# Conditioned residual kernel: h in four column groups, rows of x four to a partition, other load queues

## The chip, the core and the metric

The kernel runs on one core of one Trainium2 chip. The metric is the device time of one execution in microseconds; smaller is better. All arrays are fp32 in DRAM. The engines are TensorE (PE; its weight loads are PEld), VectorE (DVE), ScalarE (ACT), GpSimd (POOL) and SyncE (SP, which here only issues DMAs). TensorE takes `fp32r` operands (fp32 bits, one pass) or `fp32` operands, for which the profile records two matmul instructions and two weight loads for each matmul of the program.

## The reference

For each of 16 batches, x is 512 tokens by 512 channels and `cond` has 256 numbers.

```
U     = (mu @ W_dec + b_dec).reshape(B, 513, 30)      # low-rank factors from the condition
param = einsum('bik,kj->bij', U, V)                   # V: 30 x 512
x1    = x + (x @ param[:, :512] + param[:, 512])      # layer 0, a residual

styles = w @ (affine_w * gain).T + affine_b           # layer 1, again a residual
dcoefs = rsqrt(sum((weight * styles)**2, axis=2) + 1e-08)
y      = ((x1 * styles) @ weight.T) * dcoefs
out    = x1 + clip(y + bias, -256, 256)
```

Since `param` has rank 30, x @ param is computed as h = x @ U (30 numbers a token), then h @ V.

## The kernel before

**Precision.** A product of full precision is made from `fp32r` operands split in a high and a low part. Layer 1's product takes three matmuls a block: `xm_hi` with `w_hi`, `xm_hi` with `w_lo`, `xm_lo` with `w_hi`. For h, x transposed is split by ACT (`split_xt`, into `xt_hi`) and DVE (`split_xt`, into `xt_lo`), and U by ACT (`prepare`, three copies) and DVE (`u_low`, the low part) into the four groups of 32 columns of `u_stat`. So one matmul of 128 columns gives four groups of h in `h_ps`. ACT and DVE turn them (`stack_h`) into `h_stack`: two groups of h's high part, one of its low part, and the product with U's low part in the last. `v_stat` holds V's high and low parts to match.

**A batch in the steady state** (`step` of each engine, in a hardware loop over turns of two batches, two more unrolled at its end). PE's order for the batch at hand and the next one is: `main_tile` 0 (12 matmuls of 512 columns, with `rank_tile` 2 and 3 in it), `transpose_x` of the next batch (16 transposes into `xt_ps`), `main_tile` 1, `product_h` of the next batch (8 matmuls of 512 columns), `main_tile` 2, `add_rank` (4 matmuls that add h @ V to `xt_ps`, transposed), `rank_tile` 0 and 1 (h @ V by tokens), `main_tile` 3. ACT evicts: `split_xt` 4, `stack_h` 1, `split_x1` 4, `prepare` 2. DVE makes x1, scales y by `dcoefs` (`scale_y`), clips, and makes the low parts. POOL adds the bias and the residual (`add_bias`, `finish`). SP loads `x_in`, loads a row of `d_all`, and stores the result.

Each engine works strictly in the order of its code and waits on semaphores. An engine's order is written by hand.

**The opening.** W_dec (15,360 KB) comes in eight chunks by SP (`load_dec`), three buffers, and `make_u` turns a chunk into U by batches: matmuls with 32 stationary columns in four column groups of the array (`tile_position=(0, 32*t)`), 510 moving columns each. Between the chunks PE does the first batch's layer-1 product and the squares' sum for `dcoefs`. After the last chunk come the transposes of U, `u_all` (DVE), the first two `product_h`, `add_rank` and the first mixed tiles, where POOL makes the first x1. On SP's queue the loads of V (four times) and of `bdec_last` (the last bias, three times 30 elements of 4 bytes) stand between chunk 0 and chunk 1.

x, the result and `affine_w` are laid out with row t*128+p on partition p: four separate rows of 2 KB (1 KB for `affine_w`) to a partition.

Of the kernel before, what the change touches and what calls it, by code (L numbers as in the profile page):

```python
# [28 lines left out]
def build(nc, x, cond, w_dec, b_dec, v_mat, weight, bias, affine_w, affine_b, out):  # L29
# [4 lines left out]
    GR = P // 4  # L34
    CLAMP = 256.0
# [9 lines left out]
    U_BANKS = -(-K // KB)  # L45
    NT = TT
# [7 lines left out]
    with ctx:  # L54
# [20 lines left out]
        bdec_last = sb("bdec_last", [P, 1])  # L75
        u_all = sb("u_all", [P, B, CT, GR])
        u_stat = [sb(f"u_stat{n}", [P, CT, 4, GR], fp32r) for n in range(2)]
# [7 lines left out]
        style_sq = sb("style_sq", [P, CT, B])  # L85
        newton = sb("newton", [B, C])
        d_rows = sb("d_rows", [B, C])
# [4 lines left out]
        var, inv = bias_all[0:B, :], d_all[1][0:B, :]  # L92
# [4 lines left out]
        xt_hi = sb("xt_hi", [P, CT, S], fp32r)  # L97
        xt_lo = sb("xt_lo", [P, CT, S], fp32r)
# [14 lines left out]
        early_hi, early_lo = xm_hi[1], xm_lo[1]  # L113
# [64 lines left out]
        x_v = x.rearrange("b (t p) c -> b p t c", p=P)  # L178
        out_v = out.rearrange("b (t p) c -> b p t c", p=P)
# [18 lines left out]
        def _(eng):  # L198
# [10 lines left out]
            eng.dma_start(affine_rows, affine_w.rearrange("(t p) m -> p t m", p=P)).then_inc(affine_loaded, 16)  # L209
# [22 lines left out]
            eng.wait_ge(d_stored, 16)  # L232
# [43 lines left out]
        def _(eng):  # L276
# [3 lines left out]


# [18 lines left out]
            def split_xt(turn, half, tiles=range(CT), hi=xt_hi):  # L300
                b = 2 * turn + half
                for c in tiles:

                    eng.wait_ge(xt_done, CT * b + c + 1)
                    eng.activation(hi[:, c, :], xt_ps[:, c, :], ACT.Identity).then_inc(xt_hi_done, 1)  # L305

            def stack_h(turn, half, nth=None, stack=h_stack[:, :], bank=h_ps):
# [3 lines left out]
                eng.wait_ge(tab_ready, nth + 1)  # L311
# [12 lines left out]
            def prepare(turn, half):  # L324


                b = 2 * turn + half
                eng.activation(u_stat[half][:, :, 0:3, :],
                               u_all[:, b, :, :].unsqueeze(2).broadcast_to([P, CT, 3, GR]), ACT.Identity)\
                    .then_inc(u_hi_done, 1)  # L330
                eng.activation(tab[half][:, :], tab_all[:, b, :], ACT.Identity).then_inc(tab_ready, 1)
# [43 lines left out]
            split_xt(0, 1, range(2), early_hi)  # L375
# [3 lines left out]
            split_xt(0, 1, range(2, CT), early_hi)  # L379
# [19 lines left out]
            def step(turn, half, seen, last=False):  # L399
# [3 lines left out]
                split_xt(*nxt)  # L403
# [10 lines left out]
        def _(eng):  # L414
# [13 lines left out]
            eng.tensor_tensor(style_sq[:, :, :], s_view, s_view, ALU.mult).then_inc(setup_dve, 1)  # L428

            def split_xt(turn, half, tiles=range(CT), hi=xt_hi, lo=xt_lo):  # L430
                b = 2 * turn + half
                for c in tiles:

                    eng.wait_ge(xt_hi_done, CT * b + c + 1)
                    eng.tensor_tensor(lo[:, c, :], xt_ps[:, c, :], hi[:, c, :].bitcast(fp32),  # L435
                                      ALU.subtract).then_inc(xt_lo_done, 1)

            def stack_h(turn, half, nth=None, stack=h_stack, bank=h_ps):
# [3 lines left out]
                lo = slice(2 * GR, 3 * GR)  # L442
                eng.wait_ge(h_hi_done, nth + 1)
                eng.scalar_tensor_tensor(stack[lo, :], bank[lo, :], tab[half][lo, U0:U0 + 1],  # L444
                                         stack[lo, :].bitcast(fp32), ALU.add, ALU.subtract)\
                    .then_inc(h_stacked, 1)
# [561 lines left out]
```

## Time and profile before

| | us |
|---|---|
| median of three runs | 333.42 |
| lowest and highest run | 331.62, 333.56 |
| the profiled execution, whole | 331.55 |
| its span, first to last instruction | 329.6 |

| engine | busy us | share of the span | instructions |
|---|---|---|---|
| PE | 305.3 | 93% | 1521 |
| PEld | 239.1 | 73% | 1521 |
| DVE | 236.1 | 72% | 388 |
| POOL | 167.0 | 51% | 140 |
| ACT | 111.2 | 34% | 213 |

The profiled execution lasted 1.95 us more than its span, for what lies around the first and the last instruction. Busy shares are means over an opening of some 88 us, in which the DMA engines are full, and a steady state of 14 batches. What a change is worth is read in each of the two by itself.

### The profile page before, as it was taken

How to read it: one execution, taken by the hardware profiler on the slowest of the kernel's cores; microseconds unless marked ns; L12 is line 12 of the kernel's file. 1: busy time of each engine (PE TensorE's matmuls, PEld its weight loads, DVE VectorE, ACT ScalarE, POOL GpSimd, SP SyncE). 2: the span in 40 equal slices, each digit the busy share in tenths (PEclk: the TensorE clock that was granted, in tenths of full speed). 3: DMA queues.
4: the chain of work that ended last, by engine and by line, in shares of the span. 5: the costliest groups of instructions: out<-in, count | busy, mean ns of one | idle time of the engine just before them, and what ended most of it. 6: DMA issues, size and time to landing. Idle time of an engine off the chain costs nothing.

```text
span 329.6 us, 4694 instructions
## 1 busy us (share of the span) xinstructions
PE 305.3 (93%) x1521; PEld 239.1 (73%) x1521; DVE 236.1 (72%) x388; ACT 111.2 (34%) x213; POOL 167.0 (51%) x140
## 2 busy tenths in 40 slices
PE   1869998788899999999999999999999999999992
PEld 1734554656677888888788888888888888888881
DVE  0329500999689988777778787878787878787886
ACT  1626412364042333333333333333333333332300
POOL 4000000759637675757474747474747474747440
PEclk9979999999799999999999999999999999999998
DMA  6999999510513535344434353435353635262133
GB/s 177 391 314 389 386 393 366 212 35 1 195 60 111 189 129 162 129 154 127 156 129 153 126 157 127 158 121 166 114 173 107 179 102 184 92 196 87 73 136 118
DMA packets 30236, 55.82 MB, mean 169 GB/s; under 512 B 2167, under 2 KB 11147, under 8 KB 30227
## 3 DMA queue, kind: packets, MB, share of 16 engines
q1 hardware_dynamic: 29947, 55.67, 49.8%
q10 hardware_dynamic: 280, 0.03, 0.2%
q8 instruction: 5, 0.08, 0.1%
q14 instruction: 4, 0.03, 0.0%
HBM read 38.89 MB, written 16.81 MB: 169 GB/s over the span
## 4 chain that ended last, share of the span: by engine, by line
PE 81%; DMA 8%; DVE 6%; issue 1%; POOL 1%; SPq 1%; ACT 1%; DVEq 0%
PE y_ps L829 16%; PE y_ps L831 16%; PE y_ps L830 16%; PE h_ps L797 8%; PE xt_ps L779 8%; DMA dec<-in_L_cond_W_dec_dram 8%; PE xt_ps L806 4%; PE y_ps L743 3%; PE h_ps L814 2%; PE r_ps L814 2%; DVE y L604 1%; PE r_ps L847 1%; PE xt_ps L829 1%; PE xt_ps L830 1%; PE xt_ps L831 1%
## 5 line engine op out<-in xcount | busy, mean ns | idle before, releaser
L683 POOL TENSOR_TENSOR y<-y,bias_all 128x512 f32<-128x512 f32 x60 | 77.9, 1300 | 90.4 <-DVE y L485 90.4
L829 PE MATMUL y_ps<-w_hi,xm_hi 128*128 128x512 f32 x236 | 95.2, 403 | 3.1 <-DVE y L485 2.2
L831 PE MATMUL y_ps<-w_hi,xm_lo 128*128 128x512 f32 x236 | 93.8, 397 | 0.0
L830 PE MATMUL y_ps<-w_lo,xm_hi 128*128 128x512 f32 x236 | 93.7, 397 | 0.0
L690 POOL TENSOR_TENSOR x<-x,y 128x512 f32<-128x512 f32 x60 | 77.9, 1300 | 0.4 <-DVE y L491 0.4
L829 PEld LDWEIGHTS y_ps<-w_hi,xm_hi 128*128 128x128 f32 x236 | 44.7, 189 | 14.7 <-DVE y L485 2.6
L305 ACT ACTIVATE xt_hi<-xt_ps 128x512 fp32r<-128x512 f32 x60 | 31.2, 604 | 67.3 <-PE xt_ps L779 67.2
L831 PEld LDWEIGHTS y_ps<-w_hi,xm_lo 128*128 128x128 f32 x236 | 44.7, 189 | 10.7
L830 PEld LDWEIGHTS y_ps<-w_lo,xm_hi 128*128 128x128 f32 x236 | 44.7, 189 | 9.8
L485 DVE TENSOR_TENSOR y<-y_ps,d_all 128x512 f32<-128x512 f32 x59 | 40.2, 682 | 10.4 <-PE y_ps L831 10.3
L321 ACT ACTIVATE xm_hi<-xt_ps,tab 128x512 fp32r<-128x512 f32 x60 | 36.5, 688 | 32.4 <-PE xt_ps L806 32.4
L453 DVE SCALAR_TENSOR_TENSOR xm_lo<-xt_ps,tab,xm_hi 128x512 fp32r<-128x512 f32 x60 | 41.2, 744 | 3.4 <-ACT xm_hi L321 3.4
L435 DVE TENSOR_TENSOR xt_lo<-xt_ps,xt_hi 128x512 fp32r<-128x512 f32 x60 | 37.2, 675 | 7.0 <-ACT xt_hi L305 7.0
L491 DVE TENSOR_SCALAR y<-y 128x512 f32<-128x512 f32 x60 | 36.1, 604 | 0.8 <-POOL y L683 0.4
L707 POOL TENSOR_TENSOR y<-y,d_all 128x512 f32<-128x512 f32 x4 | 5.0, 1276 | 51.9 <-DMA d_all<-d_dram 51.9
L313 ACT ACTIVATE h_stack<-h_ps,tab 128x512 fp32r<-128x512 f32 x14 | 9.6, 688 | 61.4 <-PE h_ps L797 61.4
L779 PE MATMUL xt_ps<-ident,x_in 128*128 128x128 f32 x240 | 28.8, 273 | 0.0
L779 PEld LDWEIGHTS xt_ps<-ident,x_in 128*128 128x128 f32 x240 | 27.1, 141 | 2.0
L444 DVE SCALAR_TENSOR_TENSOR h_stack<-h_ps,tab,h_stack 32x512 fp32r<-32x512 f32 x14 | 10.5, 748 | 24.8 <-ACT h_stack L313 24.8
L472 DVE TENSOR_TENSOR x<-r_ps,x_in 128x512 f32<-128x512 f32 x30 | 20.5, 685 | 6.6 <-PE r_ps L814 6.6
L472 DVE TENSOR_TENSOR x<-h_ps,x_in 128x512 f32<-128x512 f32 x30 | 20.5, 685 | 3.2 <-PE h_ps L814 3.2
L797 PE MATMUL h_ps<-xt_hi,u_stat 128*128 128x512 f32 x56 | 22.2, 397 | 0.0
(132 smaller groups left out, 313.1 us busy)
## 6 DMA issues: line engine op xcount, KB each, us to landing
x_in<-in_x_dram SPq DMA_DIRECT2D x15, 1024.0 KB, 7.6
out_dram<-x SPq DMA_DIRECT2D x15, 1024.0 KB, 5.1
dec<-in_L_cond_W_dec_dram SPq DMA_DIRECT2D x14, 1020.0 KB, 12.4
d_all<-d_dram SPq DMA_DIRECT2D x16, 256.0 KB, 3.2
dec<-in_L_cond_W_dec_dram SPq DMA_DIRECT2D x2, 540.0 KB, 9.8
x_in<-in_L_cond_weight_dram SPq DMA_DIRECT2D x1, 1024.0 KB, 8.3
x<-in_x_dram SPq DMA_DIRECT2D x1, 1024.0 KB, 10.5
out_dram<-x SPq DMA_DIRECT2D x3, 256.0 KB, 2.0
```

The source lines that it names most:

```text
L321: eng.activation(xm_hi[half][:, c, :], xt_ps[:, c, :], ACT.Identity, scale=tab[half][:, S0 + c:S0 + c + 1]).then_inc(xm_hi_done, 1)
L435: eng.tensor_tensor(lo[:, c, :], xt_ps[:, c, :], hi[:, c, :].bitcast(fp32), ALU.subtract).then_inc(xt_lo_done, 1)
L453: eng.scalar_tensor_tensor(xm_lo[half][:, c, :], xt_ps[:, c, :], tab[half][:, S0 + c:S0 + c + 1], xm_hi[half][:, c, :].bitcast(fp32), ALU. ...
L472: eng.tensor_tensor(x1[half][:, t, :], rank_ps[t % 2][:, :], x_in[half][:, t, :], ALU.add)\
L485: eng.tensor_tensor(y[:, t, :], y_ps[t % 2][:, :], d_all[half][:, :], ALU.mult)\
L683: eng.tensor_tensor(y[:, t, :], y[:, t, :], bias_all[:, :], ALU.add).then_inc(biased, 1)
L690: eng.tensor_tensor(x1[half][:, t, :], x1[half][:, t, :], y[:, t, :], ALU.add).then_inc(out_ready, 1)
L779: last = eng.matmul(xt_ps[:, c, t * P:(t + 1) * P], (source or x_in[half])[:, t, c * P:(c + 1) * P], ident[:, :], is_transpose=True, start ...
L797: last = eng.matmul(bank[:, :], u_c, parts[part][:, c, :], start=c == 0 and part == 0, stop=c == CT - 1 and part == 1)
L829: eng.matmul(bank, xm_hi[half][:, c, toks], w_hi[:, c, :], start=c == 0, stop=False)
L830: eng.matmul(bank, xm_hi[half][:, c, toks], w_lo[:, c, :], start=False, stop=False)
L831: last = eng.matmul(bank, xm_lo[half][:, c, toks], w_hi[:, c, :], start=False, stop=c == CT - 1)
```

## The change

1. **h.** `product_h` no longer takes split operands. ACT keeps x transposed as plain fp32 (`keep_xt`, into `xt`, two buffers) and U as plain fp32 (`u_now`). For each of the four blocks c, four fp32 matmuls of 32 stationary and 128 moving columns go to the four column groups, one for each tile of tokens. DVE's `split_xt` and `u_low` are gone.
2. **The stack.** `stack_h` now gathers the four quarters: ACT four times 32x128 and a copy of 32x512, DVE four times 32x128. The stack has 96 rows instead of 128, so `add_rank` and `rank_tile` contract over 96.
3. **Place.** In the loop, `product_h` stands in the middle of `main_tile` 1 (after its second block of three matmuls), no longer behind it. DVE's `stack_h` stands before `scale_y` 1.
4. **Layout.** Row 4*p+t of x, result and `affine_w` lies on partition p: 8 KB (4 KB) in one piece.
5. **Opening.** V and the last bias are loaded from ACT's queue, the bias as four rows of 30 on one partition, added by a small matmul with `ones`. The style sums run in four column groups, so that `dcoefs` is worked out on 128x128 instead of 16x512 and stored by four DMAs. `transpose_x(0, 0)` stands before `make_u(0)`.

```
-        x_v = x.rearrange("b (t p) c -> b p t c", p=P)
-        out_v = out.rearrange("b (t p) c -> b p t c", p=P)
+        x_v = x.rearrange("b (p t) c -> b p t c", p=P)
+        out_v = out.rearrange("b (p t) c -> b p t c", p=P)
...
-            eng.dma_start(affine_rows, affine_w.rearrange("(t p) m -> p t m", p=P)).then_inc(affine_loaded, 16)
+            eng.dma_start(affine_rows, affine_w.rearrange("(p t) m -> p t m", p=P)).then_inc(affine_loaded, 16)
...
+            eng.wait_ge(zeroed, 1)
+            for g in range(LAST_GROUPS):
+                eng.dma_start(bdec_last[:, g, 0:K], b_dec[C * K:(C + 1) * K].rearrange("(a k) -> a k", a=1))\
+                    .then_inc(bdec_last_loaded, 16)
...
-                eng.activation(stack, bank[:, :], ACT.Identity, bias=tab[half][:, U0:U0 + 1])\
-                    .then_inc(h_hi_done, 1)
+                for g in range(4):
+                    quarter, toks = slice(g * GR, (g + 1) * GR), slice(g * P, (g + 1) * P)
+                    eng.activation(stack[0:GR, toks], bank[quarter, 0:P], ACT.Identity,
+                                   bias=tab[half][quarter, U0:U0 + 1]).then_inc(h_hi_done, 1)
+                eng.wait_ge(h_hi_done, 4 * (nth + 1))
+                eng.activation(stack[GR:2 * GR, :], stack[0:GR, :].bitcast(fp32), ACT.Identity).then_inc(h_copied, 1)
...
                 for c in range(CT):
-                    u_c = u_stat[half][:, c, :, :].rearrange("p g k -> p (g k)")
-                    for part, parted in enumerate((xt_hi_done, xt_lo_done)):
-
-                        eng.wait_ge(parted, CT * b + c + 1)
-                        last = eng.matmul(bank[:, :], u_c, parts[part][:, c, :], start=c == 0 and part == 0,
-                                          stop=c == CT - 1 and part == 1)
+
+                    eng.wait_ge(xt_kept, CT * b + c + 1)
+                    for g in range(4):
+                        last = eng.matmul(bank[g * GR:(g + 1) * GR, 0:P], u_now[half][:, c, :],
+                                          xt[half][:, c, g * P:(g + 1) * P], start=c == 0, stop=c == CT - 1,
+                                          tile_position=(0, g * GR))
...
-                main_tile(turn, half, 1, seen)
-                if not last:
-                    product_h(*nxt, seen + 1)
+                main_tile(turn, half, 1, seen,
+                          between=lambda c: product_h(*nxt, seen + 1) if c == 1 and not last else None)
```

PE's order in the loop body, from `rank_tile` 3 to `add_rank`. Before (L779 transposes, L829 to L831 the main tiles, L797 `product_h`, L806 `add_rank`):

```order
L779 MATMUL xt_ps<-ident,x_in 128x128 x16
L829 MATMUL y_ps<-w_hi,xm_hi 128x512
L830 MATMUL y_ps<-w_lo,xm_hi 128x512
L831 MATMUL y_ps<-w_hi,xm_lo 128x512
...
L796 REGISTER_ALU
L797 MATMUL h_ps<-xt_hi,u_stat 128x512
L797 MATMUL h_ps<-xt_lo,u_stat 128x512
...
L829 MATMUL y_ps<-w_hi,xm_hi 128x512
L830 MATMUL y_ps<-w_lo,xm_hi 128x512
L831 MATMUL y_ps<-w_hi,xm_lo 128x512
L806 MATMUL xt_ps<-h_stack,v_stat 128x512 x4
```

and with the change (there L752 is the transpose, L804 to L806 the main tiles, L769 `product_h`, L780 `add_rank`):

```order
L752 MATMUL xt_ps<-ident,x_in 128x128 x16
L804 MATMUL y_ps<-w_hi,xm_hi 128x512
L805 MATMUL y_ps<-w_lo,xm_hi 128x512
L806 MATMUL y_ps<-w_hi,xm_lo 128x512
...
L767 REGISTER_ALU
L769 MATMUL h_ps<-xt,u_now 32x128 x4
L767 REGISTER_ALU
L769 MATMUL h_ps<-xt,u_now 32x128 x4
...
L780 MATMUL xt_ps<-h_stack,v_stat 128x512 x4
```

Twelve matmuls of a main tile stood between the transposes and `product_h`; now it is six. The eight wide matmuls became sixteen narrow ones, and 18 main-tile matmuls instead of 12 lie between them and `add_rank`.

DVE's order in the opening, between the last sums of U and the first x1 split (L539 `u_all`, L435 `split_xt`, L462 `u_low`, L444 `stack_h`), before:

```order
L539 TENSOR_TENSOR u_all<-y_ps,bdec_col 128x2x4x16
L435 TENSOR_TENSOR xm_lo<-xt_ps,xm_hi 128x512
L462 TENSOR_TENSOR u_stat<-u_all,u_stat 128x4x32
L435 TENSOR_TENSOR xm_lo<-xt_ps,xm_hi 128x512 x2
L462 TENSOR_TENSOR u_stat<-u_all,u_stat 128x4x32
L553 TENSOR_TENSOR x_1<-h_ps,d_all 128x512
L444 SCALAR_TENSOR_TENSOR h_stack<-r_ps,tab,h_stack 32x512
```

and with the change (L523 `u_all`, L438 `stack_h`):

```order
L523 TENSOR_TENSOR u_all<-y_ps,bdec_col 128x2x4x16
L531 TENSOR_TENSOR x_1<-h_ps,d_all 128x512
L438 SCALAR_TENSOR_TENSOR h_stack<-r_ps,tab,h_stack 32x128 x4
```

Five operations between the last part of U and the first stack are gone from DVE, and the stack itself is in four pieces.

## Rows read from the trace of the kernel before

**Rows 1.** Chain that ended last: start us, us, what (one batch, of 14)
```profile
148.29 1.75 PE xt_ps L779 x16
...
152.81 1.86 PE h_ps L797 x8
```

**Rows 2.** Busy us of each engine (xinstructions) in one batch, granted clock, DMA share, GB/s
```profile
148.12:164.77 16.65, 16.65 (x81) 13.72 (x80) 12.97 (x22) 5.68 (x11) 10.19 (x9) 1.00 0.44 142
```

**Rows 3.** PE in order of time: start us, us, around one `make_u` (L743)
```profile
37.83 0.40 PE L831 MATMUL xt_ps<-w_hi,xm_lo 128*128 128x512 f32 x1
38.16 1.92 PE L743 MATMUL y_ps<-dec,cond_t 128*32 128x510 f32 x16
40.01 0.50 PE L829 MATMUL xt_ps<-w_hi,xm_hi 128*128 128x512 f32 x1
40.35 0.39 PE L830 MATMUL xt_ps<-w_lo,xm_hi 128*128 128x512 f32 x1
```

**Rows 4.** PE weight loads in order of time, inside another `make_u`
```profile
28.55 0.13 PEld L743 LDWEIGHTS y_ps<-dec,cond_t 128*32 128x32 f32 x4 [0.30 <-issue]
28.98 0.13 PEld L743 LDWEIGHTS y_ps<-dec,cond_t 128*32 128x32 f32 x4 [0.30 <-issue]
```

**Rows 5.** PE, ACT and DVE in order of time in one batch
```profile
148.13 1.91 PE L779 MATMUL xt_ps<-ident,x_in 128*128 128x128 f32 x16
149.79 0.48 PE L829 MATMUL y_ps<-w_hi,xm_hi 128*128 128x512 f32 x1
...
148.76 2.07 ACT L305 ACTIVATE xt_hi<-xt_ps 128x512 fp32r<-128x512 f32 x4 [4.73 <-PE xt_ps L779]
...
150.10 2.47 DVE L435 TENSOR_TENSOR xt_lo<-xt_ps,xt_hi 128x512 fp32r<-128x512 f32 x4
...
155.49 0.75 DVE L444 SCALAR_TENSOR_TENSOR h_stack<-h_ps,tab,h_stack 32x512 fp32r<-32x512 f32 x1 [1.81 <-ACT h_stack L313]
```

**Rows 6.** Groups by shape: xcount, busy us, mean ns, idle before
```profile
L363 ACT ACTIVATE vt_hi<-r_ps,tab_all 128x128 fp32r<-128x128 f32 x4 | 1.1, 368 | 1.8 <-PE r_ps L866 1.8
L529 DVE SCALAR_TENSOR_TENSOR vt_lo<-r_ps,tab_all,vt_hi 128x128 fp32r<-128x128 f32 x4 | 1.1, 344 | 0.3 <-ACT vt_hi L363 0.3
L357 ACT ACTIVATE v_stat<-v_raw 128x512 fp32r<-128x512 f32 x1 | 0.6, 615 | 0.0
```

**Rows 7.** Register instructions of PE's sequencer, lines L772 and L788, 145 to 150 us
```profile
L772 PEldq FUSED_REGOPS  x1: 37/37/37, 145.8 to 145.8; - x1
L788 PEldq FUSED_REGOPS  x1: 37/37/37, 149.2 to 149.2; - x1
```

**Rows 8.** Stretches of the opening, columns as in rows 2
```profile
3.00:6.00 3.00, 0.00 (x0) 0.00 (x0) 0.00 (x0) 1.54 (x3) 1.05 (x2) 1.00 0.76 174
16.50:19.50 3.00, 0.03 (x5) 0.00 (x1) 0.00 (x0) 0.00 (x0) 0.00 (x0) 1.00 1.09 213
45.00:48.00 3.00, 3.00 (x16) 2.18 (x20) 0.00 (x0) 0.58 (x1) 0.00 (x0) 1.00 1.05 391
80.00:90.00 10.00, 7.84 (x28) 5.95 (x27) 8.13 (x14) 0.71 (x2) 7.34 (x6) 0.83 0.40 134
```

**Rows 9.** Chain that ended last, from the last chunk of W_dec to the first mixed tile
```profile
55.87 0.71 PE y_ps L743 x8
...
62.82 0.53 ACT u_stat L328
63.38 1.32 DVE u_stat L462
...
65.22 0.67 DVE xm_lo L435
65.89 1.35 DVE u_stat L462
67.29 2.13 PE y_ps L797 x8
```

**Rows 10.** Waits: engine, what waited <- for whom: us in total, times, longest
```profile
PE y_ps L829 <- DVE y L485: 2.2, 1, 2.2
```

More of the change, by code:

```diff
@@ L34, in build @@
     GR = P // 4
+    RANKS = 3 * GR
     CLAMP = 256.0
@@ L74, in build @@
         bdec_col = sb("bdec_col", [P, CT, K])
-        bdec_last = sb("bdec_last", [P, 1])
+        bdec_last = sb("bdec_last", [1, 4, GR])
+        ones = sb("ones", [1, B])
         u_all = sb("u_all", [P, B, CT, GR])
-        u_stat = [sb(f"u_stat{n}", [P, CT, 4, GR], fp32r) for n in range(2)]
+        u_now = [sb(f"u_now{n}", [P, CT, GR]) for n in range(2)]
         v_raw = sb("v_raw", [P, C])
@@ L327, in prepare @@
                 b = 2 * turn + half
[L328 to L331, printed above, removed]
+                eng.activation(u_now[half][:, :, :], u_all[:, b, :, :], ACT.Identity)
+                eng.activation(tab[half][:, :], tab_all[:, b, :], ACT.Identity).then_inc(u_ready, 1)
             def keep_rows(q):
@@ L427, in _ @@
             eng.wait_ge(setup_dve, 5)
[L428 to L436, printed above, removed]
+            eng.wait_ge(zeroed, 5)
+            eng.tensor_tensor(style_sq[:, :, 0:B], s_view, s_view, ALU.mult).then_inc(setup_dve, 1)
             def stack_h(turn, half, nth=None, stack=h_stack, bank=h_ps):
                 nth = 2 * turn + half if nth is None else nth
[L442 to L446, printed above, removed]
+                for g in range(4):
+                    quarter, toks = slice(g * GR, (g + 1) * GR), slice(g * P, (g + 1) * P)
+                    eng.wait_ge(h_hi_done, 4 * nth + g + 1)
+                    last = eng.scalar_tensor_tensor(stack[2 * GR:3 * GR, toks], bank[quarter, 0:P],
+                                                    tab[half][quarter, U0:U0 + 1], stack[0:GR, toks].bitcast(fp32),
+                                                    ALU.add, ALU.subtract)
+                last.then_inc(h_stacked, 1)
             def split_x1(turn, half, tiles=range(CT)):
@@ L645, in step @@
                     scale_y(turn, half, 3, seen)
-                if not (isinstance(turn, int) and turn == B // 2 - 1):
-                    u_low(turn + 1, half)
                 if last:
@@ L837, in main_tile @@
                     between(CT - 1)
[L840 removed]
             eng.wait_ge(setup_act, 11)
             transpose_x(0, 0, first_x)
+            make_u(0)
             eng.wait_ge(setup_dve, 6)
             for c in range(CT):
[L847 removed]
+                for g in range(4):
+                    last = eng.matmul(r_ps[g * BG:(g + 1) * BG, 0:P], style_sq[:, c, :], w_sq[:, c, g * P:(g + 1) * P],
+                                      start=c == 0, stop=c == CT - 1, tile_position=(0, g * BG))
             last.then_inc(setup_pe, 1)
```

121 lines of the change are left out of this document (51 added, 70 removed).

## The prediction

> **What bounds the kernel now.** I read the chain of waits first, because the busy shares are means over two very different stages. In the steady state the chain consists of nothing but PE pieces, and in each batch they repeat: 1.75 us of transposes, 1.86 us of `product_h` [rows 1], and the tiles between them. Then I cut a batch out of the steady state by windows: PE is busy for 16.65 of 16.65 us at the full clock, DVE for 13.0, POOL for 10.2, ACT for 5.7 [rows 2]. So in 14 batches PE has no gap, and a microsecond taken from PE is a microsecond of the kernel as long as nobody else becomes late. Second, the opening: the DMA engines are full (share 1.0 and more) until the last chunk of W_dec has landed, where PE starts at 55.87 us [rows 8, 9]; from there a chain runs through ACT, DVE and PE to the first mixed tile, and PE's last long wait is one of 2.2 us for DVE's `scale_y` [rows 10]. The close, where DVE finishes the last batch, is untouched but for addresses.
>
> **`product_h` on PE.** The eight wide matmuls (1.86 us) go. The new ones have no row of their own, but `make_u` is their pattern: fp32, 32 stationary columns, four column groups. There, the four weight loads of a round start together, and the rounds follow each other after 0.43 us [rows 4]. A round streams 510 columns, so 0.84 ns a column, and 128 columns take 0.107 us. The transposes, also fp32 with 128 moving columns, take 1.75 / 16 = 0.109 us each [rows 1]. I take 0.11 us for a round. Four blocks times two records of an fp32 matmul make eight rounds: 0.88 us.
>
> The change of the array's shape costs more. From the last wide matmul before a `make_u` to the second after it, 40.35 - 37.83 = 2.52 us pass [rows 3]. Four rounds of 0.43 us and two wide matmuls of 0.233 us (1.86 / 8) account for 2.19, so going there and back costs 0.33 us. The new `product_h` interrupts a main tile and pays it in full: 0.88 + 0.33 = 1.21 us instead of 1.86, which saves 0.65 us a batch. Fourteen batches lie in the PE-bound stage: **-9.1 us**. The Trainium skill says the same as a warning (TensorEngine Tiling (Array Packing), Key Properties: changing the tiling mode drains TensorE). The trace agrees, and prices it at 0.33 us. Without the rule the sum would be 4.6 us (14 x 0.33) better; the rows of `make_u` include the drain, so mine holds it.
>
> **Is its input there?** ACT's four evictions end at 148.76 + 2.07 = 150.83 us, and PE, which leaves the transposes at 149.79, reaches the moved `product_h` six matmuls (1.4 us) later, at 151.2 [rows 5]. So the last quarter of x is ready 0.4 us early, and it is needed only 0.66 us into the product. DVE's part, which ended at 152.57 [rows 5] and would have been late here, is gone. Free, but thin.
>
> **The stack.** No row shows ACT or DVE on 32x128. The nearest are 128x128: ACT 0.368, DVE 0.344 us; ACT's copy of 32x512 is bounded by 128x512 at 0.615 [rows 6]. Below, one piece can't be under a third of that, above it may cost as much as a whole old stack (0.75) [rows 5]. I take 4 x 0.37 + 0.62 = 2.1 us on ACT, DVE ending with it. It must be done within 18 main-tile matmuls, 4.2 us. Hidden; with pieces at 0.75 us it would take 3.6, still hidden. On DVE 2.5 + 0.28 + 0.75 us go and 1.4 come: its 13 us fall to 11. ACT goes from 5.7 to 7. Neither bounds 16.0 us. Queued behind `stack_h` on DVE is `scale_y` 1, for which PE's `main_tile` 3 waits, some 5 us later.
>
> **The opening.** Two stretches of the DMA stream are slow: 174 GB/s at 3 to 6 us, with `affine_w` in 1 KB pieces, and 213 at 16.5 to 19.5 us, behind V and the 4-byte pieces of the last bias, against 391 when W_dec alone flows [rows 8]. They lose 1.7 and 1.4 us. Nothing says that other pieces of the same bytes lose nothing: the gain is between 0 and 3.1 us. I take half of the first and half of the second, **-1.5 us** for the last chunk's landing. PE, which was nearly level with the stream, gains more than that (transposes moved into a wait, style sums in a quarter of the columns, DVE's reciprocal on a quarter of the elements), so the stream is what is left. These edits are worth nothing by themselves as long as it is the bound; if the stream gained 3 us, they would be needed.
>
> Behind the last chunk the chain loses DVE's two low parts of U (1.32 and 1.35 us) and a split of 0.67 [rows 9]. From `u_all`'s end (62.8) to the first `add_rank` (67.29 + 2.13 = 69.42) it took 6.6 us. New: `u_now` and `tab` 0.5, two evictions of x 1.1, the end of the first product 0.4, its stack 2.1, and nearly nothing else, since the second product runs meanwhile: 4.1 to 4.5 us. That is -2.2 us at `add_rank`. But the second stack, five pieces instead of one on ACT, stands in front of the later x1 splits and gives 0.8 to 1.4 back. I take **-1.2 us**. POOL idled in front of its first x1 until ACT handed it a rank tile, so it follows.
>
> **The clock.** At 80 to 90 us the mean granted clock was 0.83 [rows 8], that is a stretch at 1.2 instead of 2.4 GHz, which cost 10 x 0.17 = 1.7 us; PE had stood still for the 2.2 us of [rows 10] just before. That wait stays (PE waits for DVE, and DVE for POOL's x1), so I leave the loss in; it is good for 1.7 us either way.
>
> **Sum.** -9.1 - 1.5 - 1.2 = -11.8 us against the profiled execution's own time, 331.55: 319.8. Its three companions without a profile had a median of 333.42, 1.9 above; I name **320.5**, 12.9 below that median.
>
> **Rivals.**
>
> *A. PE is not fed fast enough; the gain of `product_h` is halved or gone.* A batch now needs 48 + 4 + 4 + 16 + 32 = 104 matmul records instead of 80, each with a load, and 64 of these instructions fall into 0.88 us: one in 14 ns. For: no row shows more than one record in 0.109 us over a longer stretch [rows 1]. Against: the loads of a round start together [rows 4], and the sequencer runs ahead: its register instruction behind tile 1, L788, ran at 149.2 us, when PE still had 5 transposes and 12 matmuls before it [rows 5, 7]. So 17 records (34 instructions) can wait ready in the queue, and about 30 must be issued while the product runs. At r ns each the product takes 30 x r, and it is hurt when r is over 29; at r = 40 the saving falls to 0.3 us a batch, 4.6 in all: 325 us. Chance 0.22.
>
> *B. The same mechanism, but on the other side: slower.* Between L772 and L788 the sequencer issued 56 instructions in 3.4 us, 61 ns each [rows 7]. If that is its pace and not just the full queue's, the moved product takes 30 x 0.061 + 0.1 (register instructions) + 0.33 = 2.3 us, 0.4 more than before: +5.9 us; and the two products of the opening, 128 instructions in a row, give back 2 us there. Result 331.5 + 5.9 - 2.7 + 2 = 337. It decides from r = 48 ns on, where 30 x r + 0.43 is 1.86. Against it: a lead of 17 records in the middle of a full stretch looks like the length of a queue rather than like a pace that just kept up. Chance 0.06. The Trainium skill (TensorE: Matmul & The Clock Gate, Wait — 56ns, not 53.3ns?) gives about 62 ns per MATMUL when the sequencer decodes it in software, and about 25 ns as the floor otherwise; the first is this rival, and the trace's 61 ns may be it or a coincidence.
>
> *C. The opening doesn't move.* The stream loses to V from ACT's queue what it lost to it from SP's, and the longer stacks take back the rest: 331.55 - 9.1 = 322.5, or 324 against the median. Chance 0.15, inside my range.
>
> *D. More than I say:* both slow stretches go in full and the clock doesn't fall. 319.8 - 1.6 - 1.7 = 316.5. Chance 0.12.
>
> **The numbers.** The forecast has 0.45, C and D lie beside it, A and B above. To leave out no more than 2 in 10 the range runs from D's 316 to somewhat above A: 316 to 328. A measurement here tells a change of about 1% (3.3 us) from none. Faster by over 1% are the forecast, C, D and nearly all of A: 0.91. A's far end is within 1%: 0.04. Slower: 0.05.
>
> **What would show it.** A batch in the steady state takes 16.0 us and PE stays busy throughout. Eight rounds of `product_h` lie 0.11 us apart; the wide matmul behind them begins some 0.2 us late. With A or B the rounds of the third and fourth block lie further apart than those of the first. ACT's last eviction ends before PE asks for it; if PE waits there, the new place is too early. The last chunk lands near 54.3 us, and the steady state begins near 85 us. I am wrong if the period is over 16.3 us, or if `add_rank` waits for the stack.

## The result and the profile after

The changed kernel takes 334.45 us (median of 20 runs, 333.00 to 337.14), the kernel before 332.76 (20 runs beside them, 331.62 to 334.63). The ratio is 1.005, 95% interval 1.003 to 1.007: no change that counts, where the prediction named 320.5 us and a range of 316 to 328. All 14 us of the error have to be found. The profiled execution lasted 337.05 us (span 334.9), so it lies 2.6 above its median, and some of what it shows of the opening is its own.

From the page of the changed kernel, parts 1 and 5 (group, xcount | busy us, mean ns | idle before it and who ended that):

```profile
PE 303.6 (91%) x1931; PEld 227.4 (68%) x1931; DVE 232.8 (69%) x356; ACT 130.8 (39%) x277; POOL 166.7 (50%) x142
...
L478 DVE TENSOR_SCALAR y<-y 128x512 f32<-128x512 f32 x60 | 71.9, 1200 | 39.2 <-POOL y L656 39.2
...
L313 ACT ACTIVATE h_stack<-h_ps,tab 32x128 fp32r<-32x128 f32 x56 | 20.2, 361 | 32.6 <-PE h_ps L769 31.5
...
L438 DVE SCALAR_TENSOR_TENSOR h_stack<-h_ps,tab,h_stack 32x128 fp32r<-32x128 f32 x56 | 19.5, 348 | 2.4 <-ACT h_stack L313 1.3
```

One batch of the changed kernel by windows, columns as in rows 2:

```profile
149.61:166.46 16.85, 16.51 (x106) 12.76 (x104) 13.76 (x21) 6.86 (x15) 10.13 (x8) 1.00 0.39 140
```

Against [rows 2]: a batch takes 16.85 us instead of 16.65, and PE now has gaps in it. DVE, which has lost four subtractions, is not at 11 us but at 13.76. The first group says why: `clip`, which the change doesn't touch (`y <- y`, both in SBUF), takes 1200 ns on average. In the page of the kernel before the same operation reads:

```profile
L491 DVE TENSOR_SCALAR y<-y 128x512 f32<-128x512 f32 x60 | 36.1, 604 | 0.8 <-POOL y L683 0.4
```

DVE and then POOL in order of time, the same batch of the changed kernel (L459 `make_x1`, L478 `clip`, L472 `scale_y`, L438 `stack_h`, L448 `split_x1`; L656 `add_bias`, L663 `finish`):

```profile
150.34 0.67 DVE L459 TENSOR_TENSOR x<-h_ps,x_in 128x512 f32<-128x512 f32 x1
151.21 1.50 DVE L478 TENSOR_SCALAR y<-y 128x512 f32<-128x512 f32 x1 [0.20 <-POOL y L656]
152.63 0.68 DVE L472 TENSOR_TENSOR y<-y_ps,d_all 128x512 f32<-128x512 f32 x1
154.70 1.50 DVE L478 TENSOR_SCALAR y<-y 128x512 f32<-128x512 f32 x1 [1.39 <-POOL y L656]
156.24 1.44 DVE L438 SCALAR_TENSOR_TENSOR h_stack<-h_ps,tab,h_stack 32x128 fp32r<-32x128 f32 x4
157.70 0.69 DVE L472 TENSOR_TENSOR y<-y_ps,d_all 128x512 f32<-128x512 f32 x1
159.80 1.51 DVE L478 TENSOR_SCALAR y<-y 128x512 f32<-128x512 f32 x1 [1.40 <-POOL y L656]
161.22 0.68 DVE L472 TENSOR_TENSOR y<-y_ps,d_all 128x512 f32<-128x512 f32 x1
161.83 2.71 DVE L448 SCALAR_TENSOR_TENSOR xm_lo<-xt_ps,tab,xm_hi 128x512 fp32r<-128x512 f32 x4
...
165.66 0.41 DVE L478 TENSOR_SCALAR y<-y 128x512 f32<-128x512 f32 x1
```
```profile
149.90 1.28 POOL L656 TENSOR_TENSOR y<-y,bias_all 128x512 f32<-128x512 f32 x1 [2.23 <-DVE y L472]
151.14 1.29 POOL L663 TENSOR_TENSOR x<-x,y 128x512 f32<-128x512 f32 x1
153.39 1.28 POOL L656 TENSOR_TENSOR y<-y,bias_all 128x512 f32<-128x512 f32 x1 [0.97 <-DVE y L472]
154.63 1.29 POOL L663 TENSOR_TENSOR x<-x,y 128x512 f32<-128x512 f32 x1
158.47 1.29 POOL L656 TENSOR_TENSOR y<-y,bias_all 128x512 f32<-128x512 f32 x1 [2.55 <-DVE y L472]
159.72 1.29 POOL L663 TENSOR_TENSOR x<-x,y 128x512 f32<-128x512 f32 x1
```

`add_bias` ends, and both engines start at once: POOL `finish` of the tile before, DVE `clip`, 0.07 us behind it. Three times a batch `clip` lasts 1.50 us, until POOL is through; the fourth, with POOL idle, lasts 0.41. `make_x1`, which has one operand in PSUM, keeps its 0.67 beside POOL's `add_bias` (150.34). So `clip` is held: its record is longer than when it runs alone, and it lasts as long as POOL's does. Behind the holds everything of the batch shifts: `scale_y` 0 at 3.0 us behind the transposes instead of 1.4 (149.50 in the kernel before), `split_x1` at 12.2 instead of 10.3 (158.46 there), and PE ends up waiting for `xm_lo` and for x1. The waits of PE and PEld:

```profile
PE y_ps L804 <- DVE xm_lo L448: 3.3, 9, 1.4
...
PEld r_ps L788 <- DVE x L459: 7.9, 13, 0.7
```

And the chain that ended last, which was nothing but PE in [rows 1], now goes by POOL's `finish` with long stretches of "issue" between:

```profile
151.14 1.29 POOL x L663
152.43 0.93 issue
...
154.63 1.29 POOL x L663
155.92 2.52 issue
```

It doesn't show the hold as a wait: a held operation counts as busy. The mean duration of one operation, against itself before, shows it. With its three waits for `add_bias` (0.20, 1.39 and 1.40) DVE's 13.76 us of work come to 16.75 of the 16.85: its column is full, with the holds and these waits in it.

**By stages**, from the first transposes of the steady state: they start at 79.30 us instead of 78.00; from there to the last ones 221.94 us instead of 219.95; from there to the end 33.66 instead of 31.65. All three are longer in the profiled execution, where 9.1 us were to be won in the middle. (In the close a clip of 1.50 us at 319.71 stands ahead of `scale_y` 0 once more, and PE waits 0.44 us for that `scale_y`.)

**The kernel before showed it too.** Its DVE and POOL rows near the end, not looked at for the prediction:

```profile
316.67 1.35 DVE L604 TENSOR_TENSOR y<-y,bias_all 128x512 f32<-128x512 f32 x1
...
319.85 0.69 DVE L604 TENSOR_TENSOR y<-y,bias_all 128x512 f32<-128x512 f32 x1
```
```profile
316.18 1.29 POOL L690 TENSOR_TENSOR x<-x,y 128x512 f32<-128x512 f32 x1 [0.43 <-DVE y L491]
```

The same operation takes 1.35 us beside POOL and 0.69 alone. In its loop the clips beside POOL took 0.59 to 0.64 and those alone 0.41 to 0.43; they were short because something else lay over POOL's addition, and `clip` came when that was nearly or quite done. It was something different at each of the three places:

```profile
148.93 0.64 DVE L491 TENSOR_SCALAR y<-y 128x512 f32<-128x512 f32 x1
152.49 0.59 DVE L491 TENSOR_SCALAR y<-y 128x512 f32<-128x512 f32 x1
156.27 0.43 DVE L491 TENSOR_SCALAR y<-y 128x512 f32<-128x512 f32 x1
```
```profile
148.01 1.29 POOL L690 TENSOR_TENSOR x<-x,y 128x512 f32<-128x512 f32 x1
151.50 1.30 POOL L690 TENSOR_TENSOR x<-x,y 128x512 f32<-128x512 f32 x1
155.01 1.29 POOL L690 TENSOR_TENSOR x<-x,y 128x512 f32<-128x512 f32 x1
```

Ahead of `clip` 3 of the batch before (148.93) stood `u_low` (0.28) and `make_x1` 2 and 3, which waited 0.52 and 0.25 us for PE's rank tiles. Ahead of `clip` 0 (152.49) stood `split_xt` (four reads of PSUM, 2.47 us in [rows 5]). Ahead of `clip` 1 (156.27) stood `stack_h` [rows 5], which the change has moved in front of `scale_y` 1. The change takes away `u_low`, `split_xt` and this place of `stack_h`, and once DVE is late `make_x1` 2 doesn't wait for PE either (149.75, straight behind `scale_y` 3).

The Trainium skill (SBUF — State Buffer, Who interferes with whom) says that VectorE's second pair of SBUF ports is GpSimd's only pair, that a `tensor_scalar` from SBUF to SBUF can use it, as an operation with two SBUF inputs uses its read port, and that the one that starts second blocks until the first is done. The traces agree, 1.50 against 0.41 us for the one and 1.35 against 0.69 for the other.

### The profile page after: what moved, and what is told of

Read it like the earlier page. It is cut to its first block, busy times and chain, and to the rows that moved or that the text cites. A ratio compares the mean times of both kernels' runs of the same rounds, so it can differ in the third digit from the quotient of the medians.

```text
span 334.9 us, 5551 instructions
## 1 busy us (share of the span) xinstructions
PE 303.6 (91%) x1931; PEld 227.4 (68%) x1931; DVE 232.8 (69%) x356; ACT 130.8 (39%) x277; POOL 166.7 (50%) x142
## 4 chain that ended last, share of the span: by engine, by line
issue 45%; POOL 25%; DMA 13%; PE 6%; DVE 5%; SPq 2%; ACT 2%; POOLq 1%; DVEq 0%; ACTq 0%
POOL x L663 21%; DMA dec<-in_L_cond_W_dec_dram 13%; POOL y L656 3%; SPq L203 2%; DVE y L579 1%; DVE y L472 1%; PE y_ps L880 1%; PE y_ps L804 1%; PE y_ps L716 1%; ACT h_stack L313 1%; POOL x L688 1%; PE y_ps L805 1%; PE y_ps L806 1%; DVE y L581 1%; DVE y L478 1%
## 5 line engine op out<-in xcount | busy, mean ns | idle before, releaser
L656 POOL TENSOR_TENSOR y<-y,bias_all 128x512 f32<-128x512 f32 x60 | 77.2, 1288 | 94.8 <-DVE y L472 94.8
L804 PE MATMUL y_ps<-w_hi,xm_hi 128*128 128x512 f32 x236 | 98.5, 417 | 6.6 <-DVE xm_lo L448 3.3
L478 DVE TENSOR_SCALAR y<-y 128x512 f32<-128x512 f32 x60 | 71.9, 1200 | 39.2 <-POOL y L656 39.2
L806 PE MATMUL y_ps<-w_hi,xm_lo 128*128 128x512 f32 x236 | 93.8, 398 | 0.0
L663 POOL TENSOR_TENSOR x<-x,y 128x512 f32<-128x512 f32 x60 | 77.9, 1301 | 0.4 <-DVE y L478 0.4
L303 ACT ACTIVATE xt<-xt_ps 128x512 f32<-128x512 f32 x64 | 33.5, 602 | 80.4 <-PE xt_ps L752 80.4
L804 PEld LDWEIGHTS y_ps<-w_hi,xm_hi 128*128 128x128 f32 x236 | 45.0, 190 | 25.7 <-issue 8.9
L806 PEld LDWEIGHTS y_ps<-w_hi,xm_lo 128*128 128x128 f32 x236 | 44.8, 190 | 10.8
L448 DVE SCALAR_TENSOR_TENSOR xm_lo<-xt_ps,tab,xm_hi 128x512 fp32r<-128x512 f32 x60 | 40.9, 735 | 1.3 <-ACT xm_hi L323 1.3
L472 DVE TENSOR_TENSOR y<-y_ps,d_all 128x512 f32<-128x512 f32 x59 | 40.2, 681 | 0.4
L313 ACT ACTIVATE h_stack<-h_ps,tab 32x128 fp32r<-32x128 f32 x56 | 20.2, 361 | 32.6 <-PE h_ps L769 31.5
L752 PE MATMUL xt_ps<-ident,x_in 128*128 128x128 f32 x240 | 28.8, 272 | 0.0
L752 PEld LDWEIGHTS xt_ps<-ident,x_in 128*128 128x128 f32 x240 | 27.2, 140 | 1.8
L459 DVE TENSOR_TENSOR x<-r_ps,x_in 128x512 f32<-128x512 f32 x30 | 20.2, 674 | 2.2 <-PE r_ps L788 2.2
L438 DVE SCALAR_TENSOR_TENSOR h_stack<-h_ps,tab,h_stack 32x128 fp32r<-32x128 f32 x56 | 19.5, 348 | 2.4 <-ACT h_stack L313 1.3
L459 DVE TENSOR_TENSOR x<-h_ps,x_in 128x512 f32<-128x512 f32 x30 | 20.2, 675 | 0.9 <-PE h_ps L788 0.9
L716 PE MATMUL y_ps<-dec,cond_t 128*32 128x510 f32 (+1 forms) x128 | 16.2, 585 | 4.7 <-DMA dec<-in_L_cond_W_dec_dram 4.7
L523 DVE TENSOR_TENSOR u_all<-y_ps,bdec_col 128x256 f32<-128x256 f32 (+1 forms) x6 | 3.1, 577 | 23.7 <-PE y_ps L880 23.7
```

Of the source, the lines that this page charges most:

```text
L303: eng.activation(xt[half][:, c, :], xt_ps[:, c, :], ACT.Identity).then_inc(xt_kept, 1)
L448: eng.scalar_tensor_tensor(xm_lo[half][:, c, :], xt_ps[:, c, :], tab[half][:, S0 + c:S0 + c + 1], xm_hi[half][:, c, :].bitcast(fp32), ALU. ...
L459: eng.tensor_tensor(x1[half][:, t, :], rank_ps[t % 2][:, :], x_in[half][:, t, :], ALU.add)\
L472: eng.tensor_tensor(y[:, t, :], y_ps[t % 2][:, :], d_all[half][:, :], ALU.mult)\
L478: eng.tensor_scalar(y[:, t, :], y[:, t, :], CLAMP, -CLAMP, ALU.min, ALU.max).then_inc(clipped, 1)
L656: eng.tensor_tensor(y[:, t, :], y[:, t, :], bias_all[:, :], ALU.add).then_inc(biased, 1)
```

## Is it the hold?

Theory H: three holds of 1.1 us a batch sit on the chain. Rival P: `product_h`'s place inside tile 1 and the long stack behind it are late, and the clip is a symptom. "Step" below is the time from one batch's transposes to the next. Ratios are to the kernel before, timed beside each run, with their 95% interval.

**short_finish** and **short_finish_before**: take the suspected cause away, in the changed kernel and in the one before.

```diff
-                eng.tensor_tensor(x1[half][:, t, :], x1[half][:, t, :], y[:, t, :], ALU.add)
+                eng.tensor_tensor(x1[half][:, t, 0:8], x1[half][:, t, 0:8], y[:, t, 0:8], ALU.add)
```

> The changed kernel, but GpSimd's last addition of a tile (x <- x, y) runs over 8 of its 512 columns, so most of the output lacks y: 1.30 us of GpSimd goes down to some 0.1, four times a batch. Theory H (hold): three of VectorE's four clips in a batch take 1.50 us instead of 0.41 because they start within 0.1 us behind that addition and are kept until it ends; those holds sit on the chain that sets the batch. Then every clip takes 0.41 to 0.45 us, the batch goes from 16.85 to 16.0 to 16.2 us, TensorE's waits in the loop go, and the time is about 334.4 - 14 x 0.75 - 1.3 (last batch) = 322.5 us (321 to 325). Rival P (place): the batch is longer because product_h now stands inside tile 1 and its long tail of pieces (ACT, then VectorE) is late; the clips' length is only a symptom. Then the batch stays at 16.7 to 16.9 us and the time at 332 to 335.

> The same cut (GpSimd's last addition over 8 columns, output incomplete) in the kernel before. There TensorE is never waiting in the loop. Theory H: its clips (0.59 to 0.64 where they overlap GpSimd) fall to 0.41, and the time stays within 1% of 332.8, because the holds there lie beside TensorE's work; batch 16.65. If the cut alone made this kernel faster by more than 1%, the gain of the cut in the changed kernel would say nothing about the change.

Measured: 319.56 us (ratio to before 0.959, 0.954 to 0.965), steps of 16.0 from the second on; and 327.81 (0.985, 0.979 to 0.991), steps of 16.65 from the second on. The clip of the first:

```profile
L478 DVE TENSOR_SCALAR y<-y 128x512 f32<-128x512 f32 x60 | 26.9, 451 | 36.7 <-POOL y L656 36.7
```

The batch comes down to the forecast's 16.0 us. But the kernel before gained 5.6 us (1.5%) as well, which H had not expected; by what was written ahead of the run, the time of short_finish then proves nothing by itself. The steps do: those of the kernel before don't move (16.65) where those of the changed kernel fall from 16.85 to 16.0. What moves in the kernel before is its first step, 16.75 us instead of 19.88, and its three clips there take 1.68 us instead of 3.85. So there were holds before the change too, in the opening batch (below). The edit also shortens POOL's own work; scale_first below leaves that whole.

**product_behind**: rival P's own test.

```diff
-                main_tile(turn, half, 1, seen,
-                          between=lambda c: product_h(*nxt, seen + 1) if c == 1 and not last else None)
+                main_tile(turn, half, 1, seen)
+                if not last:
+                    product_h(*nxt, seen + 1)
```

> The changed kernel with product_h put back behind main tile 1, where the kernel before has it. Rival P: the batch falls below 16.4 us and the time below 328. Theory H: the holds stay (VectorE's clip at 1.1 to 1.3 us on average) and the time stays at 333 to 337 us, or is longer, as stack_h now starts 1.4 us later while VectorE's column is already late.

Measured: 334.03 us (1.002, 0.999 to 1.005), step 16.84, clip 1179 ns. `product_h`'s place on PE has no part in it, and P falls. DVE's `stack_h` stayed ahead of `scale_y` 1 here; its new place, which uncovers `clip` 1, was not undone by itself in any run.

**scale_first**: leave the holds, take what counts out from behind them.

```diff
                 make_x1(turn, half, 3, seen)
+                scale_y(turn, half, 0, seen)
                 if seen >= 1:
                     clip(*prev, 3)
-                scale_y(turn, half, 0, seen)
...
-                else:
-                    clip(turn, half, 1)
                 scale_y(turn, half, 2, seen)
                 if last:
                     end_whole_tile(half, 2)
+                else:
+                    clip(turn, half, 1)
```

> The changed kernel with two swaps on VectorE and nothing removed: scale_y 0 goes ahead of clip 3 of the batch before, and scale_y 2 ahead of clip 1. Theory H: the clips are still held (1.0 to 1.5 us where they start behind GpSimd's addition), but TensorE's bank and split_x1 no longer stand behind them: split_x1's first piece starts some 2 us earlier in the batch (9.7 to 10.3 us behind the first transpose instead of 12.2), batch 16.0 to 16.2 us, time 321 to 326 us. Rival P: the order of clips and scalings does not matter as long as product_h stands in tile 1; batch 16.7 or more, 332 to 335 us.

Measured: 321.16 us (0.963, 0.957 to 0.969), step 16.01 from the second on. One batch by windows, then rows of DVE and POOL:

```profile
145.70:161.71 16.01, 16.01 (x105) 12.98 (x104) 11.83 (x20) 6.88 (x15) 10.40 (x9) 1.00 0.41 148
```
```profile
148.72 1.49 DVE L478 TENSOR_SCALAR y<-y 128x512 f32<-128x512 f32 x1 [1.18 <-POOL y L656]
...
155.14 0.57 DVE L478 TENSOR_SCALAR y<-y 128x512 f32<-128x512 f32 x1
155.63 2.71 DVE L448 SCALAR_TENSOR_TENSOR xm_lo<-xt_ps,tab,xm_hi 128x512 fp32r<-128x512 f32 x4
```
```profile
148.65 1.27 POOL L663 TENSOR_TENSOR x<-x,y 128x512 f32<-128x512 f32 x1
...
155.39 1.47 POOL L656 TENSOR_TENSOR y<-y,bias_all 128x512 f32<-128x512 f32 x1
```

PE is busy for 16.01 of 16.01 us. `clip` 0 is still held for 1.1 us, and nobody minds. Where `clip` started first (155.14), POOL's addition is the longer one: 1.47 instead of 1.29.

**scale_0_first** and **scale_2_first**: the two swaps singly (the first and the second hunk of the diff above).

> The changed kernel with the first of scale_first's two swaps alone: scale_y 0 ahead of clip 3 of the batch before. Theory H with the chain worked out: scale_y 0 leaves the held clip and runs 2.2 us earlier, clip 0, the pieces of stack_h and scale_y 1 follow, and split_x1 starts 10.6 us behind the transposes instead of 12.2; TensorE needs it from 12.7 on. Batch 16.0 to 16.2 us, time 321 to 324 us: this swap alone gives all or nearly all of the gain. If the hold of clip 1 counts as much, the batch stays at 16.3 or more and the time at 326 or more.

> The changed kernel with the second swap alone: scale_y 2 ahead of clip 1. Scale_y 0 stays behind the held clip. Clip 1 is then held ahead of split_x1, which starts at 11.7 us behind the transposes instead of 12.2: batch 16.3 to 16.6 us, time 326 to 331 us. If it gives 16.0 too, either hold alone is within TensorE's slack; if it stays at 16.8, clip 1 is not on the chain.

Measured: 323.17 us (0.969, 0.966 to 0.972), step 16.03; and 326.87 (0.981, 0.978 to 0.983), step 16.26. The hold ahead of `scale_y` 0 costs most; either swap alone gives more than half of the gain. The first batch time came as forecast, though `split_x1` starts 11.4 us behind the transposes there and not 10.6; the second lies 0.04 us under its forecast.

**reads_back**: put the covering work back, with no use for its result.

```diff
+            def read_xt(turn, half):
+                for c in range(CT):
+                    eng.wait_ge(scratch_done, CT * (2 * turn + half - 3) + 1 + max(c - 1, 0))
+                    eng.wait_ge(xt_kept, CT * (2 * turn + half) + c + 1)
+                    eng.tensor_tensor(scratch[:, c % 2, :], xt_ps[:, c, :], xt[half][:, c, :],
+                                      ALU.subtract).then_inc(scratch_done, 1)
...
                 scale_y(turn, half, 0, seen)
+                if not last:
+                    read_xt(*nxt)
```

> The changed kernel with work added: VectorE's four subtractions that read xt_ps (0.67 us each) are put back behind scale_y 0, as split_xt stood there, with a result that nobody uses. VectorE gets 2.6 us more a batch. Theory H: they lie over GpSimd's addition, clip 0 starts when GpSimd is done and takes 0.41 to 0.65 us instead of 1.50, so most of the added work is paid by the hold that goes: clips 0.9 to 1.1 us on average, batch 16.7 to 17.2 us, time 332 to 338. If VectorE's work simply added up, the batch would go to 16.85 + 2.6 = 19.4 us and the time to 370.

Measured: 334.23 us (1.003, 1.001 to 1.005), step 16.86, so 2.47 us of added DVE work a batch cost 0.01. Two rows of DVE:

```profile
150.26 2.47 DVE L483 TENSOR_TENSOR scratch<-xt_ps,xt 128x512 f32<-128x512 f32 x4
152.65 0.60 DVE L488 TENSOR_SCALAR y<-y 128x512 f32<-128x512 f32 x1
```

At this place that is the pattern of the kernel before: `clip` 0 takes 0.60 us behind the reads. What `split_xt` took from DVE, its absence gave to 1.39 us of waiting for `add_bias` and 1.1 of hold. The holds of `clip` 3 and of `clip` 1 are still there (1.50 and 1.51 us), and the batch is as long as ever: `split_xt` was the cover of one hold of three.

## The opening

**first_clips_later**: three clips of the first batch are held in a row, just ahead of the `scale_y` that PE waits for (scale_first, DVE):

```profile
77.39 4.33 DVE L478 TENSOR_SCALAR y<-y 128x512 f32<-128x512 f32 x3
...
82.83 0.68 DVE L472 TENSOR_TENSOR y<-y_ps,d_all 128x512 f32<-128x512 f32 x1
```

```diff
-            for t in range(1, NT):
-                clip_first(t)
+            clip_first(1)
...
             scale_y(0, 1, 0, 1)
+            for t in range(2, NT):
+                clip_first(t)
```

> scale_first (321.2 us) with one more move on VectorE, in the opening: clips 2 and 3 of the first batch go behind scale_y 0 of the second. In scale_first three clips in a row are held 1.5 us each behind GpSimd's additions from 77.4 to 81.7 us, scale_y 0 comes at 82.8, and TensorE waits 2.45 us for it (83.56). Theory H: scale_y 0 comes at 80.2 to 80.9, TensorE waits under 0.5 us there, the step from the transposes at 78.2 to the next (19.49 us) falls to 16.5 to 17.5, and the time to 318 to 319.5 us. Rival (GpSimd's own row of additions is the bound there): the step stays above 18.5 us and the time at 320.5 to 322.

> The kernel before with the opening's move alone (clips 2 and 3 of the first batch behind scale_y 0 of the second). Its loop is bound by TensorE and stays at 16.65 us. Theory H: the first step inside the loop, 19.87 us before (16.75 with the short addition), falls to 16.7 to 17.5 us and the time from 332.8 to 329.5 to 331.5, so the hold cost the kernel before its 1 to 3 us there too. Rival (GpSimd's own row of additions is the bound): the step stays above 19 us, the time at 332 to 333.5.

Measured, on top of scale_first: 319.71 us (0.961, 0.957 to 0.966), first step 16.13, and this DVE sequence:

```profile
81.12 0.69 DVE L472 TENSOR_TENSOR y<-y_ps,d_all 128x512 f32<-128x512 f32 x1
81.73 1.18 DVE L478 TENSOR_SCALAR y<-y 128x512 f32<-128x512 f32 x2
```

In the kernel before: 330.43 us (0.992, 0.989 to 0.995), first step 17.23 instead of 19.88. PE's wait for `scale_y` [rows 10] is gone in both. It was thus no need of the work but came of the holds.

The first step of scale_first's profile, 19.49 us, is no fair measure of the gain. In product_behind, small_loads_back and x_in_behind, where DVE's opening is as in scale_first, it is 16.5 to 16.7 us. There the first transposes come 1.4 to 2.1 us later, PE waits 0.60 to 0.85 us for `scale_y`, and the granted clock stays 1.00 from 80 to 88 us. In scale_first PE waits 2.05 us, and the clock is 0.62 at 84 to 88. The second transposes of the steady state, which count both, start at 95.35 us in first_clips_later, at 96.8 in small_loads_back and x_in_behind and at 97.69 in scale_first. So the move is worth some 1.4 to 2.3 us. first_clips_later has the lowest median of the full kernels, 12.1 us below the kernel before in the same comparison; its interval overlaps that of scale_first.

**small_loads_back**: the term of 1.5 us for the DMA stream, undone in scale_first (the loads of the last bias follow those of V, and both go from ACT's queue).

```diff
                 load_dec(q)
+                if q == 0:
+                    eng.wait_ge(zeroed, 2)
+                    for g in range(4):
+                        eng.dma_start(v_raw[g * GR:g * GR + K, :], v_mat).then_inc(v_loaded, 16)
...
```

> scale_first with the loads of V and of the last bias back on SP's queue behind the first chunk. The prediction gave the move 1.5 us: then the last chunk's first matrix work (56.32 in scale_first) comes at 57.5 to 58 and the time is 322 to 323. Theory M: the small pieces only moved their dip in the rate (282 to 340 GB/s from 9 to 14 us instead of 168 to 280 from 16 to 20), and what was won there went to the loads behind the last chunk, which share its rate: last chunk at 56.0 to 56.8, time 320 to 322.

Measured: 321.80 us (0.969, 0.964 to 0.974); PE starts on the last chunk at 56.74 us instead of 56.32. Windows of the two slow stretches, in the changed kernel and then in small_loads_back:

```profile
10.00:12.00 2.00, 2.00 (x10) 2.00 (x11) 0.27 (x1) 0.64 (x2) 0.00 (x0) 1.00 1.04 325
12.00:14.00 2.00, 2.00 (x16) 2.00 (x14) 1.68 (x3) 1.72 (x4) 0.00 (x0) 1.00 0.98 303
```
```profile
16.00:18.00 2.00, 2.00 (x12) 2.00 (x11) 0.00 (x0) 1.15 (x2) 0.00 (x0) 0.55 1.08 216
18.00:20.00 2.00, 2.00 (x14) 1.04 (x16) 0.00 (x0) 1.49 (x4) 0.00 (x0) 0.60 1.04 285
```

The slow stretch moved and became shallower, worth 0.4 us in the opening, from one profile each, and nothing that the whole time shows.

**x_in_behind**: is the last chunk late because later loads share the stream?

```diff
-            eng.dma_start(x_in[1][:, :, :], x_v[1]).then_inc(x_loaded[1], 16)
...
             eng.dma_start(d_all[1][:, :], d_dram[1].partition_broadcast(P)).then_inc(d_loaded[1], 16)
+            eng.wait_ge(u_made, CHUNKS - 1)
+            eng.dma_start(x_in[1][:, :, :], x_v[1]).then_inc(x_loaded[1], 16)
```

> scale_first with the loads of the second and third x moved behind the four row loads and held until seven of the eight chunks have been used. Theory M (the last chunk shares the rate with 1 to 2 MB issued behind it): the last chunk's matrix work starts at 54.5 to 55.5 instead of 56.32; the second x is needed at 60.1 and lands at about 59 to 60.5, so 0.5 to 1.3 us of it may arrive at the end: time 319.5 to 320.8. If the last chunk stays within 0.3 us of 56.3, the later loads are not what it waits for.

Measured: 322.24 us (0.970, 0.964 to 0.975); the last chunk is used from 56.14 on, 0.18 us earlier, while the stream fell to 297 GB/s at 54 to 56 us. So the loads behind it are not what it waits for, and theory M falls. (The edit made PE wait 1.61 us for that x at 61.69, so its time says nothing on the last chunk.) What fixes its landing at 56 us in both kernels stays open.

**x_rows_back**: x and the result in the old layout.

```diff
-        x_v = x.rearrange("b (p t) c -> b p t c", p=P)
-        out_v = out.rearrange("b (p t) c -> b p t c", p=P)
+        x_v = x.rearrange("b (t p) c -> b p t c", p=P)
+        out_v = out.rearrange("b (t p) c -> b p t c", p=P)
```

> scale_first with x and the result in the old layout (rows t*128+p, 2 KB pieces) and all else as there. The prediction let this edit have no part in the sum inside the loop: the batch stays at 16.01 us, the x loads take 7 to 8 us instead of 6.6, and the time is within 1 us of 321.2. If the shorter pieces sat on the path, the batch would go above 16.1 us.

Measured: 321.56 us (0.967, 0.962 to 0.971), step 16.01, x loads 7.8 us instead of 6.7. The longer pieces are hidden.

## Why the prediction was wrong

**The step that failed** is "On DVE 2.5 + 0.28 + 0.75 us go and 1.4 come: its 13 us fall to 11 ... Neither bounds 16.0 us". It took the durations of DVE's untouched operations as fixed and costed the removed `split_xt` as freed time. It was the cover that kept `clip` 0 and POOL's `finish` apart, as `u_low` and DVE's waits for PE did for `clip` 3 and the old place of `stack_h` for `clip` 1. With the covers gone `clip` starts with `finish`, three holds of 1.1 us come in, and they stand ahead of `scale_y` and `split_x1`. DVE rose to 13.8 us busy instead of falling to 11; with 3.0 us of waits for `add_bias` in its order that set the batch at 16.85, over the 16.3 from which the prediction called itself wrong. The rule of the text, that a microsecond off PE counts as long as nobody else becomes late, was right, and who would become late was not looked for in start times. Taking `scale_y` out from behind the holds brings back 13.3 of the 14 us (321.16 in scale_first against 334.45). That the holds are the cause is shown by runs; which part of the change uncovered which of them is shown by a run for `clip` 0 alone (reads_back), and for the other two read from the rows.

That scale_first comes within 0.7 us of the forecast is in part luck: of the three terms of the sum only the first came, and some 3 us that no term holds stand in for the other two. The sum itself is 11.8 us; the 12.9 of the named 320.5 is not worked out from it.

Point by point:
- **`product_h`, -9.1 us**: right in itself. In the changed kernel the wide matmul ahead of it starts at 152.52 and the second one behind it at 154.20:

```profile
152.52 0.40 PE L806 MATMUL y_ps<-w_hi,xm_lo 128*128 128x512 f32 x1
152.85 1.08 PE L769 MATMUL h_ps<-xt,u_now 128*32 128x128 f32 x32
153.86 0.50 PE L804 MATMUL y_ps<-w_hi,xm_hi 128*128 128x512 f32 x1
154.20 0.39 PE L805 MATMUL y_ps<-w_lo,xm_hi 128*128 128x512 f32 x1
```

  Less two wide matmuls (0.47) that is 1.21 us, the forecast's figure for rounds and switch together. The 16.01 us of scale_first are the forecast's batch; 14 x 0.64 = 9.0 us, and its profiled span lies 8.7 below that of the kernel before. The medians lie 12.3 apart. The profiled execution of scale_first was the slowest of its four (323.02 us), that of the kernel before (331.55) was faster than any of its 20 timed runs; no trace here shows what the other 3 us are.
- **Its input**: ACT's last eviction ends at 152.32, PE asks at 152.85. Right.
- **The stack**: pieces of 0.36 and 0.35 us, the copy 0.63: 2.1 us on ACT, as said, and ended 0.5 us before `add_rank` needs it even here. Right in size; the 4.2 us of room were nearly used up by the held clip ahead of it (154.70 to 156.20).
- **DMA stream, -1.5 us**: missed. The last chunk is used from 56.22 us on, before from 55.87. Undoing the move of the small loads cost 0.4.
- **Chain behind the last chunk, -1.2 us**: missed. In scale_first 56.32 to 78.20 is 21.9 us, before 55.87 to 78.00 is 22.1. That is the shortest of all profiles with this opening: in the changed kernel's own it is 23.1, in the other runs 22.8 to 23.9. The gain up to `add_rank` was there (10.9 us instead of 13.4, more than the 2.2 named), but what stands between there and the steady state gave back 2.3 instead of 0.8 to 1.4. PE had waited 1.42 us for the stack ahead of `add_rank` and waits 1.51 for `xm_lo` behind it, and then the granted clock of scale_first is 0.74 at 68 to 72 us and 0.83 at 72 to 76, where the kernel before has 1.00: from the first matmul behind that wait to the eighth 3.3 us pass (69.91 to 73.21) instead of the 1.6 of the full clock. So up to 1.7 us of the 2.3, an estimate from these rows, is clock, a term that the prediction put at nothing in this stretch. How much is the second stack's was not tested.
- **The clock**: it differs from one profile to the next in the opening. In that of the changed kernel:

```profile
57.00:60.00 3.00, 2.60 (x12) 2.60 (x13) 1.19 (x2) 0.35 (x1) 0.41 (x1) 0.57 1.04 318
```

  The granted clock was 0.57, so mostly 1.2 GHz, and the transposes of U that run there took 3.9 us. In scale_first they had the full 2.4 GHz and took 2.6. That is about the 1.3 us by which the steady state begins late above. The loss at 84 to 88 us, which the prediction left in, was there (0.59).
- **Rivals**: A and B, PE not fed, are out: the 32 records and their loads pass in 1.01 us, evenly. B's number, 337, was near, its mechanism not there. C, the opening that doesn't move, came true in the opening. No rival on the list let an operation that the diff leaves alone become longer.

## What to carry over

Before crediting an engine with the time of a removed operation, look at what ran on its neighbour meanwhile. List the operations whose duration varies at one shape (here 0.41 and 0.64, 0.69 and 1.35), find beside what they are long, and move them by hand to where the change will put them. A held operation costs nothing by itself: order the queue so that what the bounding engine waits for stands ahead of it.

## What the runs showed of the hardware

- DVE from SBUF to SBUF (one input, 128x512 fp32) takes 0.41 us, but 1.50 when it starts 0.07 us behind a POOL addition of 1.29 us. With one of two inputs in PSUM it takes 0.67 to 0.69 beside POOL (`make_x1` at 150.34, `scale_y` at 154.53 in scale_first) and alone.
- The order of start decides: where DVE's clip was 0.25 us ahead, POOL's addition took 1.47 us.
- The hold doesn't appear among the waits, nor as idle time.
- 32 small fp32 matmul records with a load each pass in 1.01 us in the middle of a tile. With the switch to a quarter of the array's columns and back it is 1.21 us; eight rounds at 0.11 us, an estimate from the rows of `make_u`, leave 0.33 for the switch, as beside `make_u`.
- Where PE had waited 2.05 to 2.15 us for `scale_y` in the opening, its granted clock over 84 to 88 us was 0.59 to 0.62 (the changed kernel, scale_first, the kernel before); where it had waited 0.60 to 0.85 us at the same place it was 1.00.
